# Gating by pairs at the end of layer 0's experts, and another order in layer 1's projection

## What was changed

In the experts the modulation factors of layer 1 are computed on VectorE inside the pipeline, at its last full block, and not behind it; the gating of a bank waits for that bank's two tiles and not for all eight. In the projection ScalarE scales a pair of tiles as soon as its factors are there, the split of the first four tiles is made in two pairs, VectorE's order follows, and TensorE computes the values of tiles 0 and 1 ahead of query and key, with the turns of tiles 4 to 7 in a row behind them. The idle products between the turns go from 0, 2, 0, 6 behind each turn to 6 behind the second. (New semaphore left out.)

```diff
@@ -1059,7 +1059,10 @@
                                 mm = pe.matmul(sum_ps[:, t // 2, t % 2, :], back[(b - 3) % 4][:, t * P:(t + 1) * P], y[(b - 3) % 2][:],
                                                start=(b == 3 and t % 2 == 0 and y is y_hi), stop=(b == NSB + 2 and y is y_lo),
                                                skip_group_check=True)
-                        mm.then_inc(comb_done, 1)
+                            if b == NSB + 2 and t % 2 == 1:
+                                mm.then_inc(sums_done, 1)
+                        if b < NSB + 2:
+                            mm.then_inc(comb_done, 1)
 
             @block.scalar
             def _(act):
@@ -1142,12 +1145,12 @@
                         map_back(b, 1)
                     if real(b + AHEAD):
                         read_info(b + AHEAD)
-
-                pw.slope_parts(dve)
-
-                finish_modulation(dve, mod1.rearrange("p (a b d) -> p a b d", a=2, b=3), gneg, gsign, mod_step)
-                dve.wait_ge(comb_done, NSB)
+                    if b == NSB - 1:
+                        pw.slope_parts(dve)
+                        finish_modulation(dve, mod1.rearrange("p (a b d) -> p a b d", a=2, b=3), gneg, gsign, mod_step)
+
                 for q in range(NT // 2):
+                    dve.wait_ge(sums_done, q + 1)
                     dve.tensor_tensor(part[:, q], sum_ps[:, q], gate.unsqueeze(1).to_broadcast([P, 2, D]), ALU.mult).then_inc(gated, 1)
                 for q in range(NT // 2):
                     dve.wait_ge(added, q + 1)
@@ -1287,9 +1290,10 @@
                     dve.tensor_scalar(hT[:, 1, t * P:(t + 1) * P], turn_bank(t, 1)[:, 0:P], pw.ln_cols[:, 0, 1:2], pw.ln_cols[:, 1, 1:2],
                                       ALU.mult, ALU.add).then_inc(fold1_done, 1)
 
-                def low(c):
-                    dve.wait_ge(h_hi_done, c + 1)
-                    dve.tensor_tensor(h_lo[:, :, half(c)], hT[:, :, half(c)], h_hi[:, :, half(c)], ALU.subtract).then_inc(h_lo_done, 1)
+                def low(a, b):
+                    toks = slice(a * P, b * P)
+                    dve.wait_ge(h_hi_done, b)
+                    dve.tensor_tensor(h_lo[:, :, toks], hT[:, :, toks], h_hi[:, :, toks], ALU.subtract).then_inc(h_lo_done, b - a)
 
                 def qk_rest(c):
                     for j in range(2):
@@ -1320,16 +1324,17 @@
                 normed(2)
                 factors(0)
                 normed(3)
+                factors(1)
                 shifted(4)
-                factors(1)
-                shifted(5)
                 fold(0)
                 fold(1)
-                normed(4)
+                shifted(5)
+                low(0, 2)
                 fold(2)
                 fold(3)
+                normed(4)
+                low(2, 4)
                 normed(5)
-                low(0)
                 factors(2)
                 shifted(6)
                 normed(6)
@@ -1341,7 +1346,7 @@
                 qk_rest(0)
                 fold(6)
                 fold(7)
-                low(1)
+                low(4, 8)
                 values(0)
                 dve.wait_ge(pos_step, 1)
                 dve.wait_ge(pos_ln, 2)
@@ -1375,10 +1380,11 @@
                     act.activation(hT[:, 0, t * P:(t + 1) * P], turn_bank(t, 0)[:, 0:P], ACT.Identity, scale=pw.ln_cols[:, 0, 0:1],
                                    bias=pw.ln_cols[:, 1, 0:1]).then_inc(fold0_done, 1)
 
-                def high(c):
-                    act.wait_ge(fold0_done, HT * (c + 1))
-                    act.wait_ge(fold1_done, HT * (c + 1))
-                    act.activation(h_hi[:, :, half(c)], hT[:, :, half(c)], ACT.Copy).then_inc(h_hi_done, 1)
+                def high(a, b):
+                    toks = slice(a * P, b * P)
+                    act.wait_ge(fold0_done, b)
+                    act.wait_ge(fold1_done, b)
+                    act.activation(h_hi[:, :, toks], hT[:, :, toks], ACT.Copy).then_inc(h_hi_done, b - a)
 
                 def qk_high(c):
                     for j in range(2):
@@ -1402,12 +1408,15 @@
                 act.activation(std2[:], mv[:, :, 1], ACT.Sqrt, bias=eps_col[:]).then_inc(std2_done, 1)
                 act.wait_ge(pw.rest_loaded, 48)
                 deviation(0)
+                scaled(0)
                 deviation(1)
-                scaled(0)
+                fold(0)
                 scaled(1)
-                for t in range(4):
-                    fold(t)
-                high(0)
+                fold(1)
+                high(0, 2)
+                fold(2)
+                fold(3)
+                high(2, 4)
                 deviation(2)
                 scaled(2)
                 deviation(3)
@@ -1417,7 +1426,7 @@
                 qk_high(0)
                 fold(6)
                 fold(7)
-                high(1)
+                high(4, 8)
                 value_gates(0)
                 linear_gates(0)
                 qk_high(1)
@@ -1463,19 +1472,22 @@
 
                 pe.wait_ge(nmr3_done, 1)
                 idle_products(pe, ps[0], ident, 4)
-                for t in range(4):
-                    turn(t)
-                    idle_products(pe, ps[0], ident, (0, 2, 0, 6)[t])
+                turn(0)
+                turn(1)
+                idle_products(pe, ps[0], ident, 6)
+                turn(2)
+                turn(3)
                 pe.wait_ge(pw.lo_done, 4)
-                pe.wait_ge(h_lo_done, 1)
+                pe.wait_ge(h_lo_done, 2)
+                values(0)
+                values(1)
+                pe.wait_ge(h_lo_done, 4)
                 qk(0, 0)
                 qk(1, 0)
                 turn(4)
                 turn(5)
-                values(0)
                 turn(6)
                 turn(7)
-                values(1)
                 pe.wait_ge(fold0_done, NT)
                 pe.wait_ge(fold1_done, NT)
                 values(2)
@@ -1484,7 +1496,7 @@
                 linear(0, 0)
                 pe.wait_ge(v_done, 2)
                 linear(0, 1)
-                pe.wait_ge(h_lo_done, 2)
+                pe.wait_ge(h_lo_done, 8)
                 pe.wait_ge(v_done, 4)
                 qk(0, 1)
                 qk(1, 1)
```

More of the change, by code:

```diff
@@ L973, in experts0 @@
         (onehot_done, number_done, own_done, wcol_done, up_ready, sil_done, glu_done, turned, turn_copied, hi_done, lo_done,
-         sel_ready, back_done, comb_done, gated, added, mod_step) = (
+         sel_ready, back_done, comb_done, gated, added, mod_step, sums_done) = (
             sem(n) for n in ("onehot_done", "number_done", "own_done", "wcol_done", "up_ready", "sil_done", "glu_done", "turned",
-                             "turn_copied", "hi_done", "lo_done", "sel_ready", "back_done", "comb_done", "gated", "added", "mod_step"))
+                             "turn_copied", "hi_done", "lo_done", "sel_ready", "back_done", "comb_done", "gated", "added", "mod_step", "sums_done"))
         x_loaded = [sem(f"x_loaded{i}") for i in range(4)]
```

## The program it belongs to

```python
x = x + gb * _L0_ffn_ref(h, ...)              # layer 0: gated sum of the experts
...
ga = (2 * (ga >= 0) - 1) * jnp.maximum(jnp.abs(ga), 0.25)   # layer 1: modulation
h = _layernorm(x, axis=-1) * (1 + ca) + sa
...
h = (x - mu) * jax.lax.rsqrt(var + 1e-05) * ln_gamma + ln_beta   # in _L1_attn_ref
fused = jnp.einsum('bsd,ed->bse', h, expand)
query = fused[..., :qk_dim]
key_ = fused[..., qk_dim:2 * qk_dim]
linear = fused[..., 2 * qk_dim:2 * qk_dim + expand_dim]
pre_gelu = fused[..., 2 * qk_dim + expand_dim:]
geglu = linear * jax.nn.gelu(pre_gelu, approximate=False)
```

## Where the time went without the edit

| | |
|---|---|
| median of 3 runs | 823.95 us (816.7 to 824.13) |
| profiled execution | 821.42 us, its span 819.5 us |
| TensorE products busy | 749.0 us (91%) |
| TensorE weight loads busy | 656.3 us (80%) |
| VectorE busy | 542.7 us (66%) |
| ScalarE busy | 388.1 us (47%) |
| GpSimd busy | 384.4 us (47%) |

### Profiler output for the unedited kernel

The page is one execution under the profiler, slowest core; times in us unless marked ns, Lnnn a source line. Parts: engine busy times, 40 slices in busy tenths (PEclk is TensorE's granted clock), DMA queues, the critical chain, the costliest instruction groups (busy, mean ns, idle before and its releaser), DMA issues. The chain is left out here.

```text
span 819.5 us, 15514 instructions
## 1 busy us (share of the span) xinstructions
PE 749.0 (91%) x5278; PEld 656.3 (80%) x5292; DVE 542.7 (66%) x1276; ACT 388.1 (47%) x844; POOL 384.4 (47%) x395
## 2 busy tenths in 40 slices
PE   5889999999999999999979987999398999999996
PEld 3668999998889999989979855666377888788885
DVE  4577777777777777777466657785773854755454
ACT  4465666666656666656643222332362444322221
POOL 1476777677777776776400002151200342456551
PEclk9999999999999999999999977999789999999998
DMA  8100000000000000000020084996000200233331
GB/s 315 71 11 12 11 10 0 9 10 10 10 10 10 10 5 4 10 1 1 1 85 20 27 242 136 279 289 205 1 0 1 66 1 21 66 127 117 111 104 52
DMA packets 25459, 50.58 MB, mean 62 GB/s; under 512 B 4665, under 2 KB 16057, under 8 KB 24770
## 3 DMA queue, kind: packets, MB, share of 16 engines
q1 hardware_dynamic: 22914, 41.54, 16.3%
q0 software_dynamic: 2496, 8.39, 3.3%
HBM read 47.79 MB, written 2.13 MB: 61 GB/s over the span
## 5 line engine op out<-in xcount | busy, mean ns | idle before, releaser
L484 PE MATMUL o_ps<-wv_t,ckv 128*128 128x128 f32 x1152 | 152.1, 277 | 4.8 <-DVE outT L540 4.8
L484 PEld LDWEIGHTS o_ps<-wv_t,ckv 128*128 128x128 f32 x1152 | 138.5, 192 | 11.0 <-issue 10.5
L628 POOL TENSOR_SCALAR wide<-wide,rinv 128x128 f32<-128x128 f32 (+7 forms) x128 | 95.4, 746 | 100.7 <-DVE rinv L525 100.7
L585 ACT ACTIVATE wide<-s_ps,nmax 128x128 f32<-128x128 f32 (+7 forms) x128 | 94.9, 741 | 49.8 <-DVE nmax L532 48.3
L532 DVE CUSTOM_DVE_ANT_0 s_ps<-s_ps,mask_w 128x128 f32<-128x128 f32 (+7 forms) x128 | 96.8, 756 | 11.5 <-PE s_ps L461 8.6
L609 POOL TENSOR_TENSOR ckvT<-tok_T 128x512 f32<-128x512 f32 x64 | 82.4, 1288 | 10.4 <-DVE tok_T L513 10.4
L474 PE MATMUL t_ps<-ident,wide 128*128 128x128 f32 x576 | 83.9, 273 | 1.7 <-POOL wide L628 1.5
L572 ACT ACTIVATE wv_t<-t_ps 128x512 f32<-128x512 f32 (+3 forms) x128 | 65.9, 515 | 40.1 <-PE t_ps L474 39.7
L619 POOL TENSOR_TENSOR qk_lo<-ckvT,qk_hi 128x512 fp32r<-128x512 f32 x64 | 81.9, 1281 | 6.1 <-ACT qk_hi L551 6.1
L474 PEld LDWEIGHTS t_ps<-ident,wide 128*128 128x128 f32 x576 | 69.3, 140 | 12.4 <-POOL wide L628 2.9
L461 PE MATMUL s_ps<-qk_hi 128*128 128x256 f32 (+2 forms) x192 | 76.2, 397 | 2.3 <-ACT wide L585 1.6
(11 more groups left out here) (335 smaller groups left out, 1880.2 us busy)
## 6 DMA issues: line engine op xcount, KB each, us to landing
e_up<-in_w_up SPq DMA_DIRECT2D x16, 768.0 KB, 5.4
e_dn<-in_w_dn SPq DMA_DIRECT2D x16, 384.0 KB, 6.3
wu<-in_w_up SPq DMA_DIRECT2D x14, 256.0 KB, 3.2
w_qk<-in_wq_split SPq DMA_DIRECT2D x16, 128.0 KB, 2.2
wo<-in_wo_p SPq DMA_DIRECT2D x1, 2048.0 KB, 13.3
wd<-in_w_dn SPq DMA_DIRECT2D x14, 128.0 KB, 2.7
outT<-in_L_wmod SPq DMA_DIRECT2D x3, 512.0 KB, 5.9
wide<-in_wmod_p SPq DMA_DIRECT2D x1, 1536.0 KB, 6.3
```

The lines of the kernel that those rows point to most:

```text
L484: mm = pe.matmul(o_ps[:, 0:P], ckv[:, kb, :], probsT[tv % 2][:, kb, :], start=(kb == 0), stop=(kb == tv))
L585: act.activation(out, view, ACT.Exp, bias=nmax[:, i % 4:i % 4 + 1], scale=-1.0, accum_out=rowsum[:, i % 4:i % 4 + 1]).then_inc(exp_done, 1)
L628: pool.tensor_scalar(p, p, rinv[:, t1 % 4:t1 % 4 + 1], 1.0, ALU.mult, ALU.mult).then_inc(norm_done, 1)
```

## Expected

The prediction took one chain, not throughput, to set the time where the change acts. Minus 1.35 us at the experts' end and plus 2.4 us in the projection gave about plus 1.05 us: 825.0 us, range 818.5 to 828.5.

## On the chip

The edit hardly moved the run time (+0.35%).

The kernel after the change takes 823.26 us in the median of 20 runs (819.87 to 827.91), the kernel before 820.46 us in 20 runs (815.36 to 824.13). The ratio is 1.0035, with a 95% interval of 1.002 to 1.005: slower by 2.9 us, between 1.6 and 4.1 us.

A forecast was written before the change was run, and what follows sets the result against it.

The forecast's parts named there:

- 1.35 us gained at the experts' end: End of layer 0's experts: gating and GpSimd's adds start about 1.35 us sooner, and layer 1 with them: minus 1.35 us.
- 2.4 us lost in the projection: Projection: values no longer stand between the turns, so TensorE's lead ends in two waits: plus 2.4 us.
- the fall of TensorE's clock: Projection, rival: clock halves in two new waits, 19 us of products take twice as long, about 844 us; over 1% slower: 0.06.
- TensorE's first product sooner: Projection: first product could start near 600.1 instead of 601.84 us, but values of tiles 2 and 3 wait for all folds.
- The last statistics 2.4 us later: Projection, VectorE: the new order's waits put the last statistics 2.4 us later, relative to the stage's start.
- The wait for the high part: Projection: in the new order VectorE waits for the high parts before it normalizes tile 4; no separate size given.
- A wait for the turns of tiles 2 and 3: Projection: before normalizing tile 4, VectorE waits for these turns, which stand behind six idle products of 2.25 us.
- Two waits of about 3.0 and 2.2 us on TensorE: Projection: with no values between the turns, TensorE's lead ends in waits of about 3.0 and 2.2 us.

## Afterwards

### Why the prediction came out near, and where it fell short

The change made the kernel slower by 2.9 us (1.6 to 4.1 us), or 0.35%. The prediction said plus 1.05 us, within 1%. Its two terms, 1.35 us gained at the experts' end and 2.4 us lost in the projection, were right in sign and near in size. It left out a third, the fall of TensorE's clock, which it had named only as a rival.

**The main cause.** The projection's new order costs more than the earlier end of the experts gains. With the projection's part alone the kernel took 824.33 us against 820.75 us (ratio 1.0044, interval 1.0027 to 1.006); with the experts' part alone it took 819.69 us (ratio 0.9973, 0.9956 to 0.9991). The cost has two halves:

- VectorE, whose rows come in the program's order in every profile, waits in the new order for ScalarE ahead of work that needs no wait: 1.37 us for the first high part, with the normalization of tiles 4 and 5 standing behind it, and twice 0.36 us for standard deviations. Its last statistics start 18.28 us after the projection's start instead of 16.33 us, and the third tile's values, which need all eight folds, move with them. Putting the two normalizations back ahead of the low parts brought the statistics to 17.05 us and the ratio from 1.0035 to 1.001 (0.9997 to 1.0023, which overlaps the changed kernel's 1.002 to 1.005 at its edge).
- TensorE, which now has its values done early, has nothing left between the turns and pauses 2.37 and 2.33 us. The granted clock falls from 1.00 to 0.50 and the products behind the pauses take 1.25 us longer (2.45 us in the profile of the projection's part alone). In all four profiles with the values of tiles 0 and 1 between the turns the clock is 1.00 in these products, and in all four with these values ahead of the turns it falls to 0.50. Putting only TensorE's old order back left VectorE's delay as it was and brought the ratio to 1.0011 (0.9995 to 1.0027, again an overlap at the edge).

With both orders put back the ratio is 0.9996 (0.9985 to 1.0007). The last product is then still 1.50 us later after the projection's start than with the experts' part alone (45.15 instead of 43.65 us), where the whole change makes it 3.22 us later. TensorE waits 2.8 us ahead of query and key, the clock is 0.66 in the five microseconds around them, and they take 4.15 us instead of 2.84. So the clock fell in another place. A wait of 2.33 us and a fall stand there too when only TensorE's order is put back. That the moved idle products opened this wait fits the rows, but no run moved them back alone.

The two runs that each undo one half are not told apart from each other by their intervals; the profiles tell which half each of them undid. Added up from the distances in its profile, each of the seven changed kernels comes out inside the interval of its time (the whole change at plus 2.26 us).

**Point by point.**

- The experts' end, minus 1.35 us: it measured -1.44 us from the last sum to the projection's start. The modulation factors moved into VectorE's wait pushed the row behind them by 0.34 us (it starts 5.50 us ahead of the last sum instead of 5.84 us), where half a microsecond was said. Nothing waited for it: from the experts' last turn to the last sum it takes 7.26 us in both profiles.
- TensorE's first product sooner, and worth nothing: right for the path. It started 11.34 us after the projection's start instead of 13.23 us, and the values of the third tile came no sooner. With the first product back at 13.87 us these values came at 23.53 instead of 23.29 us, while the time fell.
- The last statistics 2.4 us later: 1.95 us. The wait for the high part was foreseen. A wait for the turns of tiles 2 and 3, behind the idle products, is not in the profile; the two for the standard deviations, 0.72 us together, are, and were not named. The six idle products took 2.00 us where the prediction had 2.25, and from 1.61 to 2.77 us in the profiles of the other kernels that have the same products ahead of them, as the clock rose sooner or later. With 2.77 us, and the same orders on VectorE and ScalarE, the statistics came only 0.23 us later. Which step of the estimate was too long stays open.
- Two waits of about 3.0 and 2.2 us on TensorE: 2.37 and 2.33 us.
- The step that failed is the price of these waits. The prediction put it at nothing in its sum, and in its rival at 19 us, as if the clock would stay down to the end of the projection (by the profile before, it is 22.33 us from the third tile's values to the last product). It fell for 3 us of the products and cost 1.25 us there. In the attention it fell again, and cost 0.50 us; such a fall is in the profiles of most of the other kernels too, the experts' part alone among them, and cost between nothing and 0.70 us, so whether the change brings it is open. With both the sum is +2.26 us.
- Two things came out near by luck. The 0.45 us too much for the statistics covered part of the price that was left out. And 825.0 us, beside the 823.26 us measured, stands on a median before of 823.95 us from three runs; from the 820.46 us of twenty runs the same sum gives 821.5 us.

The rows name the granted clock by stretch: 1.00 and 0.50, with values between only where a stretch holds the change from one to the other. The Trainium skill, page "TensorE: Matmul & The Clock Gate", section "What's actually happening", states that the gate has just these two levels; the stretches of one microsecond here agree.

### What to carry to other kernels

An engine that starts sooner gains nothing if what it needs next is made by another engine; follow the chain to the next wait, and ask what the early work had been filling. In the kernel before, independent products between dependent turns kept TensorE's clock up at no cost, and moving them forward turned them into 4.7 us of pauses. Moving them back closed these and opened one of 2.33 us where they had been taken from, with a fall of the clock behind it: look at both places of a move. When a block is split so that its first part can go sooner, see what stands behind each part in the queue of the engine that makes it: work that needs no wait belongs ahead of the part that waits, and a wait that is filled in one place can open again in the next.

### What was not expected of the hardware

The clock fell after pauses that look harmless by themselves: 2.37 and 2.33 us with two turns between them, and also with the first cut to 1.2 us. It fell as well around single waits of 2.33 and 2.84 us ahead of query and key, to 0.66 in the mean from 600 to 605 us, in the two kernels with the values back between the turns. The length of a pause alone doesn't decide: at the start of the attention TensorE pauses for 1.67 and 0.53 us, with one product between, in the kernel before and in the one after; before, the clock stayed at 1.00, after, it was 0.50 from 637 to 640 us. Behind the folds the fall showed some 2 us into the second pause (1.00 up to 609 us, 0.72 in the microsecond after), and it was back at 1.00 by 613 us.

The way up varies as well. The six kernels with the changed projection run the same instructions on TensorE from its first idle product, behind a pause of 11.4 or 12.8 us, up to the turns of tiles 2 and 3. The six idle products there took 1.61, 2.00, 2.27 and three times 2.77 us, and the clock had risen within them in some profiles and not in others.

Filling a wait on VectorE moved it: with tile 4 normalized in the wait of 1.37 us, the wait for the next high part became 0.89 us, and the landmark stayed within 0.04 us. The Trainium skill, page "PSUM — Partial Sum Buffer", section "Engine vs sequencer instructions", states that the queues of ScalarE, VectorE and GpSimd are strictly first in, first out; the run agrees, since the normalization of tile 5, whose input was there, started only behind that wait, at 598.67 us.
